# First unit's queries sent straight to their rows, second batch projected in pieces, third layer norm by tiles, VectorE and GpSimd reordered at both ends

**Profile.** The page is one execution under the profiler, slowest core; times in us unless marked ns, Lnnn a source line. Parts: engine busy times, 40 slices in busy tenths (PEclk is TensorE's granted clock), DMA queues, the critical chain, the costliest instruction groups (busy, mean ns, idle before and its releaser), DMA issues.

```text
span 542.6 us, 12867 instructions
## 1 busy us (share of the span) xinstructions
PE 474.8 (88%) x4692; PEld 240.5 (44%) x4692; DVE 436.4 (80%) x1117; ACT 390.3 (72%) x733; POOL 210.2 (39%) x435
## 2 busy tenths in 40 slices
PE   0888438898999999999999999999999999989656
PEld 0344213344545555554445545454555555434423
DVE  5775646898899898989889898988989899827474
ACT  0684332457889898898889898888989678779234
POOL 6810056865533534353454435344443330300030
PEclk9989555659999999999999999999999999999958
DMA  4003899798968877897787799778777700000011
GB/s 123 1 0 130 232 319 347 250 301 285 311 208 257 267 231 223 260 297 220 241 260 239 221 251 297 224 239 279 231 221 216 239 21 3 2 4 1 0 40 39
DMA packets 82280, 102.17 MB, mean 188 GB/s; under 512 B 4890, under 2 KB 78330, under 8 KB 82218
## 3 DMA queue, kind: packets, MB, share of 16 engines
q1 hardware_dynamic: 81426, 100.86, 60.0%
q10 hardware_dynamic: 792, 0.50, 0.3%
HBM read 61.52 MB, written 39.44 MB: 186 GB/s over the span
## 4 chain that ended last, share of the span: by engine, by line
PE 65%; DMA 13%; DVE 10%; ACT 4%; SPq 3%; POOL 3%; issue 2%; DVEq 0%; ACTq 0%; POOLq 0%
PE ps L1258 20%; PE ps L1237 13%; PE ps L1246 12%; PE ps L1219 7%; DMA qe_dram<-qe_stage 5%; PE ps L1143 4%; DMA q<-max_row 4%; PE ps L1203 3%; ACT probs L804 2%; DMA bias<-qe_dram 2%; PE ps L1275 2%; DVE bias L892 1%; DVE far_max L1025 1%; SPq L454 1%; PE ps L1119 1%
## 5 line engine op out<-in xcount | busy, mean ns | idle before, releaser
L804 ACT ACTIVATE probs<-ps 128x512 f32<-128x512 f32 x512 | 278.5, 616 | 56.1 <-PE ps L1246 55.9
L1025 DVE TENSOR_REDUCE far_max<-ps 128x1 f32<-128x512 f32 x256 | 174.3, 688 | 20.7 <-PE ps L1219 18.3
L1219 PE MATMUL ps<-k,q 48*128 48x256 bf16 (+3 forms) x928 | 179.4, 295 | 8.4 <-DVE near_max L1022 8.0
L1022 DVE CUSTOM_DVE_ANT_0 score_copy<-ps,bias 128x512 bf16<-128x512 f32 x256 | 166.4, 686 | 19.2 <-PE ps L1219 10.4
L1246 PE MATMUL ps<-q,k 51*128 51x512 bf16 (+3 forms) x704 | 157.5, 321 | 0.6 <-ACT probs L804 0.6
L1237 PEld LDWEIGHTS ps<-ident,bias 64*128 64x128 f32 x1408 | 110.6, 139 | 86.2 <-ACT probs L804 78.0
L1237 PE MATMUL ps<-ident,bias 64*128 64x64 f32 x1408 | 136.5, 230 | 9.5 <-ACT probs L804 6.1
L1258 PE MATMUL ps<-probs,v_all 128*32 128x512 f32 x1024 | 136.4, 605 | 0.4 <-ACT probs L804 0.4
L797 ACT COPY qe_stage<-ps 128x512 f32<-128x512 f32 x128 | 74.0, 585 | 45.2 <-PE ps L1203 28.2
L615 POOL TENSOR_SCALAR_AFFINE_SELECT bias<-bias 128x384 f32<-128x384 f32 (+1 forms) x64 | 37.0, 578 | 140.6 <-DMA bias<-qe_dram 140.4
L1219 PEld LDWEIGHTS ps<-k,q 48*128 48x128 bf16 x928 | 69.8, 95 | 28.2 <-DVE near_max L1022 13.1
(11 more groups left out here) (102 smaller groups left out, 362.8 us busy)
## 6 DMA issues: line engine op xcount, KB each, us to landing
bias<-qe_dram SPq DMA_DIRECT2D x64, 768.0 KB, 6.8
qe_dram<-qe_stage SPq DMA_DIRECT2D x64, 512.0 KB, 8.1
q<-q_rows SPq DMA_DIRECT2D x32, 192.0 KB, 7.6
k<-k_rows SPq DMA_DIRECT2D x32, 102.0 KB
bias<-in_x SPq DMA_DIRECT2D x2, 512.0 KB, 5.8
out<-bias SPq DMA_DIRECT2D x4, 256.0 KB, 2.7
q_rows<-bias SPq DMA_DIRECT2D x1, 768.0 KB, 3.6
q_rows<-late_rows SPq DMA_DIRECT2D x1, 768.0 KB, 4.9
```

The costliest lines, as they stand in the source:

```text
L804: act.activation(probs[:, 4 * (n % 2) + t, :], ps[:, from_bank, :], ACT.Exp).then_inc(t_freed, 1)
L1022: dve.tensor_tensor_reduce(score_copy[:, t, :], ps[:, from_bank, :], bias[:, s, h, qt, :], 1.0, -3.0e38, ALU.add, ALU.max, near_max[:, par ...
L1025: dve.tensor_reduce(far_max[:, par, tile:tile + 1], ps[:, from_bank, :], AX_X, ALU.max).then_inc(s_freed, 1)
L1219: yield pe.matmul(ps[:, entry[1], P * place:P * (place + count)], q_set[rows, s, h, P * qt:P * qt + P], k_set[rows, ks, variant, P * kt:P ...
```

**Timings so far.**

| | before |
|---|---|
| median of 3 runs, us | 547.86 (544.07 to 548.45) |
| profiled execution's own time, us | 544.35 |
| its span, us | 542.6 |
| PE (TensorE matmul) busy, us | 474.8 (88%) |
| DVE (VectorE) busy, us | 436.4 (80%) |
| ACT (ScalarE) busy, us | 390.3 (72%) |
| POOL (GpSimd) busy, us | 210.2 (39%) |

**Reference program.**

```python
x = x + 0.5 * ffn(layernorm(x), ...)
x = x + attn(layernorm(x), ...)
x = x + 0.5 * ffn(layernorm(x), ...)

def attn(x, Wq, Wk, Wv, Wo, E):
    q = (x @ Wq.T)...  ; k = (x @ Wk.T)...  ; v = (x @ Wv.T)...
    q = q * (1.0 / hd) ** 0.5
    scores = einsum('bhqd,bhkd->bhqk', q, k)
    R = E[clip(pos_k - pos_q, -127, 127) + 127]
    scores = scores + einsum('bhqd,kqd->bhqk', q, R)
    return (softmax(scores) @ v).reshape(B, T, D) @ Wo.T

def ffn(x, Win, bin_, W1, b1, W2, b2, Wout, bout):
    s = einsum('btd,dm->btm', x, Win) + bin_           # m = 64
    h = relu(s[..., None] * W1 + b1)                   # 16 hidden units for each m
    g = einsum('btmh,mh->btm', h, W2) + b2
    return einsum('btm,md->btd', g, Wout) + bout
```

**Change tried.**

- The first unit's queries go from `q_split` to their rows of `q_set` by twelve small DMAs, six issued by the sync engine and six by ScalarE; the DRAM store of the queries follows after that of the keys, and the loads and stores of the first units stand in another order. `q_rows` has another layout, for which the query weights are sorted otherwise.
- VectorE finishes layer norm 0 before it begins layer norm 1, and builds the tables `e_rows` after layer norm 2 instead of before the first normalisation.
- The second batch's transposes stand before the first slot, and its projections are spread over six places of half a projection each.
- Layer norm 4 takes its moments one tile a slot and normalises two tiles a slot; the hidden units of that feed-forward step are shared out otherwise among the engines (TensorE 4 instead of 6, VectorE's own 8 instead of 6), ScalarE makes one a slot, and its `widen(2)` stands after the output projection.
- GpSimd adds the bias of the last residual only after layer norm 5. TensorE sums 10 instead of 9 hidden units in the first feed-forward step.

```diff
-PE_UNITS = (9, 10, 6, 9)
+PE_UNITS = (10, 10, 4, 9)
...
-NORM_SLOT = SLOTS - S_LEAD - 1
-XNT_SLOT = NORM_SLOT + 3
+MOMENT_SLOT = AT_SLOT + 4
+NORM_SLOT = MOMENT_SLOT + QT
+XNT_SLOT = SLOTS - S_LEAD
 S_SLOT = XNT_SLOT + 1
 RELU_SLOT = S_SLOT + 2
-RELUS = (2, 2, 2, 2, 2)
+RELUS = (1, 1, 1, 1, 1, 1, 1, 1)
...
-        q_rows = nc.dram_tensor("q_rows", [B, KS, H, T], BF16, kind="Internal").ap()
+        q_rows = nc.dram_tensor("q_rows", [B, H // 2, KS, 2 * T], BF16, kind="Internal").ap()
...
+        def first_queries(eng, base, i):
+            for r in range(len(Q_PART)):
+                if Q_PART[r] == i:
+                    rows = base + HD * r
+                    eng.dma_start(q_set[rows:rows + HD, 0, :, :], q_split[0][0:2 * HD, i, :]).then_inc(q_loaded[0], 16)
...
             def store_q(b, i):
-                rows, times = rows_of(Q_PART, i)
-                dst = q_rows[b].rearrange("(r d) a t -> (d a) r t", d=HD)[:, rows, :]
-                src = q_split[b][:, i, :].rearrange("p (o t) -> p o t", o=1).broadcast_to([P, times, T])
-                sp.dma_start(dst, src).then_inc(q_stored, 16)
+                for r in range(len(Q_PART)):
+                    if Q_PART[r] == i:
+                        sp.dma_start(q_rows[b, :, HD * r:HD * r + HD, :], q_split[b][:, i, :]).then_inc(q_stored, 16)
...
             for i in range(3):
                 sp.wait_ge(q_split_step, (1, 3, 4)[i])
-                store_q(0, i)
+                first_queries(sp, 0, i)
             for i in range(3):
                 sp.wait_ge(k_split_step, (1, 3, 4)[i])
                 store_k(0, i)
-            sp.wait_ge(q_stored, PARTS_STORED)
-            load_q(0)
-            load_q(1)
-            sp.wait_ge(k_stored, PARTS_STORED)
+            for i in range(3):
+                store_q(0, i)
+            for quarter in range(2):
+                store_qe(0, quarter)
+            sp.wait_ge(k_stored, KEYS_STORED)
             sp.wait_ge(pads_written, 48)
             load_k(0, 0)
             load_k(0, 1)
+            for quarter in range(2, 4):
+                store_qe(0, quarter)
+            sp.wait_ge(q_stored, PARTS_STORED)
+            load_q(1)
+            load_skewed(0, 0)
+            load_skewed(0, 1)
             load_q(2)
             for quarter in range(4):
-                store_qe(0, quarter)
-            load_skewed(0, 0)
-            load_skewed(0, 1)
+                store_qe(1, quarter)
             load_q(3)
-            for quarter in range(4):
-                store_qe(1, quarter)
...
+            max_rows(0)
             sp.wait_ge(x_new, 4)
             load_skewed(2, 0)
-            max_rows(0)
...
             rstd_of(0)
-            rstd_of(1)
...
             for j in range(max(PE_UNITS)):
+                if j == 3:
+                    rstd_of(1)
                 pool.tensor_scalar(w2_diag[:, j, :], ident[:], w2_c[:, j:j + 1], None, ALU.mult).then_inc(diag_ready, 1)
...
-            rstd_of(4)
             x_biased_of(0, x1[:, 0:QT, :])
             rstd_of(5)
-            pool.wait_ge(t_filled, T_DONE[UNITS - 2])
+            pool.wait_ge(xn_ready, 6 * QT)
             x_biased_of(1, x1[:, QT:2 * QT, :])
...
+            for i in range(3):
+                act.wait_ge(q_split_step, (1, 3, 4)[i])
+                first_queries(act, HB, i)
             relus(1, ACT_ORDER[1][ACT_FIRST:])
...
-            moments(0, x_in[0])
-            moments(1, x_in[1])
+            layer_norm(0, x_in[0])
+            layer_norm(1, x_in[1])
+            xn_t_copy(1)
+            dve.wait_ge(channels_loaded, 16)
+            hidden_sum(0)
+            g_total(0)
+            residual(0, x1_of[0])
+            layer_norm(2, x1_of[0])
             dve.wait_ge(e_loaded, 48)
...
-            normalised(0, x_in[0])
-            normalised(1, x_in[1])
-            xn_t_copy(1)
...
-            layer_norm(2, x1_of[0])
-            xn_t_copy(2)
...
-                if n == NORM_SLOT:
+                if MOMENT_SLOT <= n < MOMENT_SLOT + QT:
+                    moments_of_tile(n - MOMENT_SLOT)
+                if NORM_SLOT <= n < NORM_SLOT + 4:
                     dve.wait_ge(t_filled, T_DONE[UNITS - 3])
-                    layer_norm(4, x1_of[0])
+                    normalised(4, x1_of[0], range(2 * (n - NORM_SLOT), 2 * (n - NORM_SLOT) + 2))
                 if n == XNT_SLOT:
                     xn_t_copy(4)
-                if n == RELU_SLOT + 1:
+                if n == S_SLOT + 1:
                     hidden_sum(2)
...
+            def second_batch(n):
+                if n == -S_LEAD:
+                    project_q(1, [1])
+                if n in (-S_LEAD + 1, -S_LEAD + 2):
+                    project_k(1, [n + S_LEAD - 1])
+                if n in (-S_LEAD + 3, -S_LEAD + 4):
+                    first = 4 * (n + S_LEAD - 3)
+                    project_v(1, range(first, first + 4))
...
-                if n == -S_LEAD:
-                    transposes(3)
-                if n == -S_LEAD + 2:
-                    project_q(1)
-                if n == -S_LEAD + 3:
-                    project_k(1)
-                if n == -S_LEAD + 4:
-                    project_v(1)
+                    if t == 1:
+                        second_batch(n)
...
-                if n == SUM_SLOT + 1:
-                    widen(2)
...
+            transposes(3)
             pe.wait_ge(v_ready, QT)
+            project_q(1, [0])
...
                 project_out(c, 2 + c, proj_in_psum)
+            widen(2)
             transposes(5)
```

More of the change, by code:

```diff
@@ L41 @@
 KM = KS + 3
-PE_UNITS = (9, 10, 6, 9)
+PE_UNITS = (10, 10, 4, 9)
 ACT_UNITS = 4
 OWN_UNITS = tuple(INNER - n - ACT_UNITS for n in PE_UNITS)
-ACT_ORDER = ((0, 9, 1, 2, 10, 3, 4, 11, 5, 6, 12, 7, 8),
+ACT_ORDER = ((0, 10, 1, 2, 11, 3, 4, 12, 5, 6, 13, 7, 8, 9),
              (0, 10, 1, 2, 11, 3, 4, 12, 5, 6, 13, 7, 8, 9),
[1 row of a table removed]
[1 row of a table added]
              (0, 9, 1, 2, 10, 3, 4, 11, 5, 6, 12, 7, 8))
-DVE_ORDER = ((13, 9, 14, 10, 11, 15, 12),
+DVE_ORDER = ((14, 10, 11, 15, 12, 13),
              (14, 10, 11, 15, 12, 13),
-             (10, 6, 11, 7, 12, 13, 8, 14, 9, 15),
+             (8, 9, 4, 10, 5, 11, 12, 6, 13, 14, 7, 15),
              (13, 9, 14, 10, 11, 15, 12))
@@ L67 @@
 AT_SLOT = SLOTS - Q_LEAD
-NORM_SLOT = SLOTS - S_LEAD - 1
-XNT_SLOT = NORM_SLOT + 3
+MOMENT_SLOT = AT_SLOT + 4
+NORM_SLOT = MOMENT_SLOT + QT
+XNT_SLOT = SLOTS - S_LEAD
 S_SLOT = XNT_SLOT + 1
 RELU_SLOT = S_SLOT + 2
-RELUS = (2, 2, 2, 2, 2)
+RELUS = (1, 1, 1, 1, 1, 1, 1, 1)
 SUM_SLOT = RELU_SLOT + len(RELUS)
-assert sum(RELUS) == len(ACT_ORDER[2]) and SUM_SLOT < SLOTS
+assert sum(RELUS) == len(ACT_ORDER[2]) and SUM_SLOT <= SLOTS and NORM_SLOT + 4 <= XNT_SLOT
 OUT_BANK = 1
@@ L381, in macaron_attention @@
         Q_LOADS, K_LOADS = 2, 4
-        PARTS_STORED = 16 * 3
+        PARTS_STORED, KEYS_STORED = 16 * len(Q_PART), 16 * 3
         def qe_done(j):
@@ L441, in load_q @@
                 for base in (0, HB):
-                    sp.dma_start(q_set[base:base + KS, s, :, :], q_rows[u // QT, :, 2 * (u % QT):2 * (u % QT) + 2, :]
+                    sp.dma_start(q_set[base:base + KS, s, :, :], q_rows[u // QT, u % QT, :, :]
                                  ).then_inc(q_loaded[s], 16)
@@ L449, in load_k @@
                 if group == G and half == 0:
-                    sp.wait_ge(k_stored, 2 * PARTS_STORED)
+                    sp.wait_ge(k_stored, 2 * KEYS_STORED)
                 s = group % KSETS
@@ L590, in _ @@
             pool.wait_ge(rows_loaded, 16)
-            for dst, a, b in ((wq, at_q, at_k), (wk, at_k, at_v)):
-                pool.tensor_copy(dst.rearrange("p (d h) -> p d h", d=HD), w_row[:, a:b].rearrange("p (h d) -> p d h", d=HD)
-                                 ).then_inc(w_sorted_ready, 1)
+            pool.tensor_copy(wq.rearrange("p (u d h) -> p u d h", d=HD, h=2),
+                             w_row[:, at_q:at_k].rearrange("p (u h d) -> p u d h", d=HD, h=2)).then_inc(w_sorted_ready, 1)
+            pool.tensor_copy(wk.rearrange("p (d h) -> p d h", d=HD), w_row[:, at_k:at_v].rearrange("p (h d) -> p d h", d=HD)
+                             ).then_inc(w_sorted_ready, 1)
             rstd_of(2)
@@ L659, in _ @@
             clear_rest(0, 0)
-            pool.wait_ge(k_stored, PARTS_STORED)
+            pool.wait_ge(k_stored, KEYS_STORED)
             pool.wait_ge(pads_written, 48)
@@ L690, in _ @@
                         fix(v + 2, quarter)
+                if v + 2 == UNITS:
+                    rstd_of(4)
                 if v + 1 < UNITS:
@@ L825, in slot @@
                 if n == -S_LEAD + 1:
-                    xn_t_copy(3)
+                    scale_q(1)
                 if n == -S_LEAD + 3:
-                    scale_q(1)
-                if n == -S_LEAD + 4:
                     shift_k(1)
@@ L837, in slot @@
                     if t == 2:
-                        relus(2, relus_of(n)[:1])
+                        relus(2, relus_of(n))
```

(54 more changed lines are left out.)

**After the run.** Change in run time: +2.8%.

The changed kernel took 562.25 us (median of 4 runs, 559.82 to 563.77) against 546.75 us for the kernel before (median of 4 runs). The ratio is 1.0281, with a 95% interval of 1.0234 to 1.0329: 2.8% slower. The profiled execution took 560.75 us, with a span of 558.8 us.

The account below looks back on a forecast made before the run. TensorE was taken to set the pace between the first units and the tail. With 6 us gained at the loop's start and about 7 us at the tail, 548 less 13 gave 535 us, range 526 to 543 us.

Parts of the forecast that it names:

- The same bytes still have to pass; 2.5 us lost there.: Loop start: the next stage fills the DMA engines (share 1.06), so 2.5 us of the 8.5 us earlier start is lost.
- A direct transfer saves some 6 us.: Start: queries need only a 3.99 us load instead of 9.8 us by way of DRAM, saving some 6 us.
- the strongest way to a slower kernel: DMA stage absorbs the early start; more queued transfers and VectorE's longer final sum cost 5 us net: 554 us; slower 0.05.
- The early start by VectorE, 2.5 us.: Start: moving the position tables from before the first normalisation to behind layer norm 2 gives 2.5 of 3.4 us.
- The tail, 7 us.: Tail: layer norm 4 by tiles, `widen(2)` moved, faster normalisations and hidden units taken from TensorE and ScalarE save about 7 us.
- Its two later terms: Tail: `widen(2)`, 1.64 us, moves to where TensorE waits; five normalisations of 3.41 us save 1.5 us without GpSimd's addition.
- the block of normalisations: Tail: layer norm 4 holds the last unit's row maxima back 3.16 us; doing it by tiles is worth 2.5 us.
- TensorE sets the pace: Between first units and tail TensorE bounds the kernel, so gains come only from an earlier loop start or shorter tail.

Follow-up runs that it names:

- without its query part: Changed kernel with no direct loads, old query-row layout with three stores a batch, and old sync-engine queue order; the rest of the change stays: 539.22 us (0.9844).

**Why the prediction was wrong.**

The forecast was 535 us, 12 us faster; the kernel became 15.5 us slower. The main cause is the new layout of the query rows in DRAM, some 12 us. Its stores ran at a DMA share of 0.52 and 188 GB/s, where the old layout's ran at 1.01 and 379 GB/s in a kernel that differs from it by nothing else but three stores instead of six; and six stores in the old layout cost nothing clear of the noise. What stood behind them in the sync engine's in-order queue came late: put alone into the kernel before, the layout raised the time from 546.57 to 558.67 us. The second cause is the new order of that queue, 9 us.

The account, from run to run, each differing from the one above in one thing. The last three columns, in us, are read from each kernel's profiled execution: when the load of unit 1's queries was issued, and when TensorE first weighed the values with the probabilities of a slot, and did it for the ninth time of 128:

| kernel | median, us | step | unit 1's load | 1st weighing | 9th |
|---|---|---|---|---|---|
| before | 546.75 | | 56.92 | 121.0 | 145.6 |
| changed, without its query part | 539.22 | -7.5 | 51.79 | 116.7 | 142.0 |
| the same with the new layout of the rows and its six stores | 550.85 | +11.6 | 56.09 | 119.8 | 148.8 |
| the same with the twelve direct loads | 553.2 | +2.4 | 58.91 | 124.2 | 154.1 |
| the same with the new order of the queue: the changed kernel | 562.25 | +9.1 | 69.71 | 127.8 | 163.9 |

The steps are between medians taken at separate times, and the first kernel of the table took 545 to 547 us at these, so each is good to some 2 or 3 us. The order was priced with the new layout in place; the whole new order with the old layout was not run.

- **"The same bytes still have to pass; 2.5 us lost there."** This step failed. The bytes were the same, but their rate was not, and I never costed the store's new shape. I took the price of the DMA stage from one stretch of the kernel before, where the engines are full whatever the order. The loss lay ahead of that stretch and behind it. Ahead of it, put alone into the kernel before, the layout's first six stores occupied the queue for 6.43 us, where six in the old layout took 3.57, and TensorE waited 11.3 us for unit 0's queries instead of 7.3. In the changed kernel they took 7.77 us, unit 1's load went out 12.8 us later than before, and TensorE waited 17.2 us for it. Most of that delay is the order: by the table it moved this load by 10.8 us, the layout by 4.3. Behind the stretch, TensorE waited 10.9 us for unit 1's row maxima instead of 2.1. There the second batch's stores stand ahead of the last piece of unit 2's bias, and the layout alone raised this wait from 2.1 to 4.7 us in the kernel before. Most of the rest is that unit 0's row maxima were stored ahead of unit 2's skewed load: with that one pair put back the changed kernel waited 5.2 us.
- **The halved rate.** The packets were not slower, there were fewer of them at a time: a 2 KB packet took 84 ns at the median in both layouts, with 8 under way in the new and 16 in the old. The Trainium skill, page "DMA: Bandwidth & Descriptors", section "Why a DMA increments its semaphore by 16 and not by 1", says that a transfer from these queues runs on the largest number of engines up to 16 that divides the slowest dimension of both sides. By that rule the new store, whose DRAM side begins with 8 units, gets 8 engines. The trace agrees with it in the packets under way and in the mean share, 0.52 against 1.01; it does not list single engines, and no run here changed the outer size alone.
- **"A direct transfer saves some 6 us."** Less than 2 us of it came. The first position products, TensorE's matmuls of the queries with the position tables, did start at 54.53 us instead of 60.57. But 4.3 us of that came from the query parts being ready earlier (46.41 us instead of 50.67), and from there the way took 8.1 us instead of 9.9. ScalarE issues half of the direct loads, 0.7 us each, and its last hidden units, and TensorE's sums of them up to 54.5 us, stand behind that. And the first unit's products alone do not start the loop: the next unit's queries came in the changed kernel 17.6 us later than unit 0's had before. With the direct loads taken out, at the old order, the kernel was 2 to 5 us faster.
- **The order of the queue.** I named more transfers in the in-order queue, with a DMA stage that absorbs the early start, as the strongest way to a slower kernel, at 554 us. The rival was near in kind and too small, and the number of transfers, which it names, is innocent: six stores in the old layout took 547.42 us against 545.69. With all of the order put back the changed kernel took 553.2 us, 9 us less. Moving up the query loads of two units alone gave 6 us of it. Exchanging the row maxima and unit 2's skewed load cost 10 us when it was done to the kernel before. Putting it back in the changed kernel halved the wait for the row maxima, but the time stayed at 562.47 us; in the execution profiled there some 6 us went to a wait of 2.3 us for a query load and a granted clock of 0.51 behind it, from 390 to 400 us, so what the pair is worth in the changed kernel is open.
- **The clock.** It stood in no term of the forecast for the loop's start. Between the first and the ninth weighing the granted clock was 1.00 in the kernel before and without the query part, 0.84 with the layout put alone into the kernel before, and 0.79 in the changed kernel, where it fell to 0.50, the lower of its two levels, during TensorE's wait of 10.1 us and stayed there until 156 us. So this wait cost some time beyond itself; how much, no run isolates. Nor do longer waits alone decide it: with six stores in the old layout, whose waits were those of the kernel before, the clock was 0.50 from 134 to 140 us too.
- **The early start by VectorE, 2.5 us.** This came, and larger. The first normalisation began at 9.09 us instead of 14.06, since besides the tables the second batch's moments no longer stood ahead of it. Without the query part the first weighing came at 116.7 us instead of 121.0, 4.3 us earlier, and that lead was still there at the 98th (406.5 against 410.9 us).
- **The tail, 7 us.** Its two later terms came about, but the sum did not. After the last weighing the kernel gained 3.1 us (34.6 against 37.7): `widen(2)` left the chain, and the stretch from the last residual sum of attention to the end of the transposes behind it fell from 8.6 to 6.5 us. From the 117th to the 128th weighing it gained 2.4 us (36.0 against 38.4). But from the 98th to the 117th it lost 4.1 us (59.7 against 55.6), with or without the query part. I took the block of normalisations as a wait that goes away when it is cut into tiles. It was work, and spread over the slots it stands in front of VectorE's score maxima. From the 98th weighing on the changed kernel gained 1.4 us.

VectorE in a slot of the changed kernel (timeline: start us, us, line, operation) shows why:

```profile
469.02 0.28 DVE L907 BATCH_NORM_STATS2 norms<-x 128x6 f32<-128x128 f32 x1
469.34 0.18 DVE L909 BATCH_NORM_AGGREGATE norms<-norms 128x2 f32<-128x6 f32 x1
...
470.69 1.28 DVE L1050 TENSOR_REDUCE far_max<-ps 128x1 f32<-128x512 f32 x2
471.89 0.28 DVE L907 BATCH_NORM_STATS2 norms<-x 128x6 f32<-128x128 f32 x1
```

The four maxima of a slot take 2.4 us and the moments of one tile 0.4 us more, so such a slot lasts 2.87 us and has no idle time on VectorE. "TensorE sets the pace" did not hold in these slots. No run took the tiles out alone; that they make the 4.1 us is read from this trace.

What stays open: of the 13.0 us that the layout alone cost the kernel before in the profiled executions, 8.5 us stood at the ninth weighing. Another 3.1 came from the 117th to the 128th, where the granted clock was 0.50 from 489 to 495 us, behind a wait of 1.9 us for row maxima. The kernel before has the same wait, 1.9 us, and keeps its clock; so whether the layout has to do with these 3.1 us is not known.

**What to carry to other kernels.**

When a transfer gets a new shape, cost its rate and not only its bytes, and look at the DMA share while it runs alone: here a store of the same bytes in the same number of transfers ran at half the rate. In a queue that issues in order, ask of each transfer that is moved up what now stands behind it, and whether the next consumer in line can start: here the first unit's products started 6 us earlier, the second unit's load went out 13 us later, and the loop started 7 us late. Work that is spread out of a block is free only in slots in which its engine has room.

**What the runs showed of the hardware.**

- Query stores of 256 KB whose DRAM side begins with 8 units ran at a DMA share of 0.50 to 0.53 and up to 191 GB/s, with 8 packets under way at a time; the same six stores to 256 KB in one piece ran at 0.98 and 371 GB/s, with 16. A packet of 2 KB took 84 ns at the median in both.
- The issues of these six stores, put alone into the kernel before, took 0.6 us each for the first three and 1.3 to 1.6 us for the last three, with the earlier ones still under way; in the old layout they took 0.3 to 0.45 us each.
- A DMA issued by ScalarE takes ScalarE's time: six small direct loads took 0.7 us each, 4.3 us in all, ahead of its next activation.
- A stall was followed by a lower clock. TensorE waited 10.1 us up to 150.86 us; during that wait the granted clock fell from 1.00 to 0.50, which is the lower of its two levels, 1.2 GHz, and was still 0.50 from 151 to 156 us. The weighing in that stretch took 1.86 us, and the next one, with the clock back up, 1.00 us.
